# A mixture-of-experts kernel on one core: GpSimd's scatters and sends reordered and tied to TensorE's progress

## The chip, the core and the metric

The kernel runs on 1 core of a Trainium2 chip (trn2). The metric is the device time of one execution in microseconds (us). The median of three timed runs of the kernel before is 243.45 us (243.19 to 243.59). Differences under about 0.2%, some 0.5 us, can't be told from no change.

## The reference, in short

The input x is 16 sequences of 256 tokens with 128 features, 4096 tokens in all. Two sublayers follow each other, each with a layer norm ahead and a residual behind:

```python
x = x + attention(layernorm(x))     # 16 heads, scores (q.k)^2, causal, normalised by their sum, then @ Wo
x = x + moe(layernorm(x))           # softmax over 8 experts; a token's output is that of the higher-numbered
                                    # of its two best: relu((x * w) @ w1[e] + b1[e]) @ w2[e] + b2[e]
```

Since a later expert overwrites an earlier one, one expert counts for each token. So the kernel sorts the tokens by expert and runs each token through one expert of 128 x 512 x 128.

## The kernel before

**Attention.** The 16 sequences (`b` = 0 to 15; the last four are called `A, B, C, Z`) go through a pipeline: TensorE computes scores in three units per sequence (`score(b, u)`, counted by the semaphore `scored`), ScalarE squares them (`square`), GpSimd multiplies the diagonal blocks by a causal mask (`mask`), TensorE weighs the values (`weigh_first`, `weigh_second`), VectorE transposes and divides (`spread`, `divide`), TensorE projects (`project_o`), VectorE adds the residual.

**Routing.** Sequences are routed in pairs. VectorE works out each token's expert and its slot in a DRAM table of rows, `expert_rows` (`slots_ready` counts the pairs). GpSimd then writes 128 rows at a time to their slots with an indirect DMA, a *scatter* (`scatter(b, parts)`, L682 to L692; two halves per sequence, so 32 of them). Expert outputs are computed in 39 tiles of 128 rows, in two waves: the first 17 tiles hold tokens of the first six pairs only, so that the first wave can start once the scatters of sequences 0 to 11 have landed. The other 22 tiles wait until the eight scatters of `A, B, C, Z` have landed too, which come while the first wave is running.

**A tile** `t`: SyncE loads its rows from the table (`load_rows`, tile buffers `xr`, L450) and its expert's weights (`load_w1`, L445, buffers `w_t`). ScalarE normalises (`xw`, L603), TensorE transposes (L1275), ScalarE copies (`xwT`), TensorE makes the first products (`go_up`, 8 matmuls, counted by `up_done`), ScalarE and VectorE apply the relu (`hT`, L616 and L1195), TensorE makes the second products (`go_down`, 8 matmuls, two tiles later), VectorE adds them to `y_sb` (`end_y`, L1212, counted by `y_ready`). For the first eight tiles GpSimd fills `y_sb` with row plus bias ahead of that (`early_y`, L724), for the others VectorE does (`begin_y`, L1203). GpSimd *sends* the tile's 128 result rows to the output with an indirect DMA (`send_result`, L729). There are 20 buffers `xr` and 10 buffers `y_sb`: tile `t+10` begins its `y_sb`, and tile `t+20` its row load, only when the send of tile `t` has landed (`written`).

**Order.** Every engine works through its instructions in the order in which they are written, and an instruction that waits holds all behind it. SyncE waits for all first-wave scatters ahead of the first row load (L457), and for the last eight ahead of the second wave's first row load (L475). TensorE's order in the tile loop is `go_up(t)`, `go_down(t-2)`, transpose of tile `t+2`. In GpSimd's order the end of the attention, L763 to L769, has the last three scatters of the first wave just ahead of the three masks of `Z`; L770 to L781 hold the rest.

Of the kernel before, what the change touches and what calls it, by code (L numbers as in the profile page):

```python
# [13 lines left out]
def attention_moe_kernel(nc, x, Wq, Wk, Wv, Wo, gate_w, gate_b, w1, b1, w2, b2, out):  # L14
# [7 lines left out]
    NB, L, D = x.shape  # L22
    P = 128
    NTK = L // P
    H, F, HD = 16, 16, 8
    E, _, FF = w1.shape
    FC = FF // P
    TOK = NB * L
# [19 lines left out]
    UNITS = [[(0, 0), (0, 3), (0, 2)], [(0, 1), (1, 1)], [(1, 0), (1, 3), (1, 2)]]  # L48
    NU = len(UNITS)
    WIDTH = [sum(MEETS[c][1] - MEETS[c][0] for _, c in unit) for unit in UNITS]  # L50


# [15 lines left out]
    TILES = TOK // P + E - 1  # L68
# [13 lines left out]
    BEGUN = 8  # L82
# [6 lines left out]
    with ctx:  # L89
# [3 lines left out]
        def sem(name):  # L93
            return ctx.enter_context(nc.semaphore(name))
# [224 lines left out]
        up_done = sem("up_done")  # L319
# [20 lines left out]
        A, B, C, Z = range(NB - 4, NB)  # L340
# [46 lines left out]
        def experts(engine, w):  # L387

            engine.wait_ge(table_ready[w], 1)
            words = loaded(engine, expert_i[w][0:1, :], E ** PACK - 1)  # L390
            return [(words[t // PACK] >> (BITS * (t % PACK))) & (E - 1) for t in range(LENGTH[w])]
# [8 lines left out]
        def written(engine, t):  # L400

            if t >= 0:
                engine.wait_ge(y_out[t % Y], 16 * (t // Y + 1))
# [235 lines left out]
        def _(pool):  # L639
# [16 lines left out]
            def behind_scores(b, u):  # L656

                pool.wait_ge(scored, NU * b + u + 1)
# [15 lines left out]
            def norm2_root(k):  # L674
                pool.wait_ge(ln2_stats, PAIR * k + PAIR)
                nc.gpsimd.tensor_scalar_add(of_pair(ve2, k), of_pair(rows, k)[:, :, :, FACTOR],
                                            LN_EPS).then_inc(ln2_var, 1)
                pool.wait_ge(ln2_var, k + 1)
                nc.gpsimd.tensor_tensor(of_pair(rstd2, k), of_pair(ve2, k), minus_half[:, :, :],
                                        ALU.pow).then_inc(ln2_rstd, 1)  # L680

            def scatter(b, parts=range(NTK)):  # L682
                pool.wait_ge(slots_ready, b // PAIR + 1)
                if b % PAIR == 0 and 0 in parts:

                    reach = [min(-(-PT * P * k // (PADDED * P)), REGION // (PADDED * P)) for k in (b // PAIR, b // PAIR + 1)]
                    for i in range(*reach):
                        pool.wait_ge(pads_in[i], 16)
                for j in parts:
                    nc.gpsimd.indirect_dma_start(  # L690
                        out=region, out_offset=bass.IndirectOffsetOnAxis(ap=slot_i[:, b, j:j + 1], axis=0),
                        in_=rows[:, b, j, :], in_offset=None).then_inc(rows_out[b // (PAIR * EARLY)], 16)  # L692
# [28 lines left out]
            def early_y(t, e):  # L721
                pool.wait_ge(xr_in[t % XR], 16)
                written(pool, t - Y)
                nc.gpsimd.tensor_tensor(y_sb[t % Y][:, :], xr[t % XR][:, 0:D], b2_sb[:, bass.ds(e * D, D)],  # L724
                                        ALU.add).then_inc(y_early, 1)

            def send_result(t):
                pool.wait_ge(y_ready, t + 1)
                nc.gpsimd.indirect_dma_start(  # L729
                    out=out.rearrange("b l d -> (b l) d"),  # L730
                    out_offset=bass.IndirectOffsetOnAxis(ap=xr[t % XR][:, IDCOL:IDCOL + 1].bitcast(i32), axis=0),
                    in_=y_sb[t % Y][:, :], in_offset=None,
                    bounds_check=TOK - 1, oob_is_err=False).then_inc(y_out[t % Y], 16)
# [28 lines left out]
            mask(C, 2)  # L762
            behind_scores(Z, 0)  # L763
            scatter(NB - 6, [1])
            scatter(NB - 5, [0])
            behind_scores(Z, 1)
            scatter(NB - 5, [1])
            for u in range(NU):
                mask(Z, u)  # L769
            norm2_root(LAST - 1)  # L770
            e = experts(pool, 0)
            for t in range(3):
                early_y(t, e[t])
            norm2_root(LAST)
            for t in range(TILES):
                if t + 3 < BEGUN:
                    early_y(t + 3, e[t + 3])
                if t in (3, 5):
                    for b in (A, B) if t == 3 else (C, Z):
                        scatter(b)  # L780
                send_result(t)  # L781

        @block.vector
# [788 lines left out]
```

## Time and profile before

| | us |
|---|---|
| median of 3 timed runs | 243.45 |
| the profiled execution | 244.7 |
| its span (first to last instruction) | 243.0 |
| around the span | 1.7 |
| PE busy | 227.6 (94%) |
| POOL (GpSimd) busy | 179.4 (74%) |
| ACT, DVE busy | 173.0 (71%), 171.6 (71%) |
| PE busy in 177 to 190 us | 13.00 of 13.00 |

Attention fills the span up to about 157 us; the tiles run from 159 us to the end. PE is TensorE's matmuls, PEld its weight loads, POOL is GpSimd, DVE is VectorE, ACT is ScalarE, SP or SPq is SyncE, which issues DMAs. Times within the span count from its start. "Idle before" is the time for which an engine stood still ahead of an instruction, and the arrow names what the profile takes to have released it. PEclk is the granted TensorE clock: 1.00 is 2.4 GHz, 0.50 is 1.2 GHz. Ends of matmuls are modelled.

### The profile page before, as it was taken

The numbers are of one execution on the slowest core, as the hardware profiler recorded it, in microseconds if no ns is written. First come the engines' busy times: TensorE is split into PE (matmuls) and PEld (weight loads), VectorE is DVE, ScalarE is ACT, GpSimd is POOL, SyncE is SP. The second block draws the span as 40 slices with busy tenths as digits, with TensorE's granted clock in tenths as the row PEclk, the third lists the DMA queues.
The fourth block names the chain that finished last, engine by engine and source line by source line (L and its number), as shares of the span: only waits on it lengthen the run. The fifth ranks groups of instructions, "written<-read, shape, count | busy, mean of one in ns | idle before, by whom it ended". The sixth has DMA issues, their size and how long they took to land.

```text
span 243.0 us, 9363 instructions
## 1 busy us (share of the span) xinstructions
PE 227.6 (94%) x3248; PEld 188.4 (78%) x3248; DVE 171.6 (71%) x709; ACT 173.0 (71%) x331; POOL 179.4 (74%) x188
## 2 busy tenths in 40 slices
PE   7898999999999999999999997679999999999992
PEld 2676777777776777777777765479999999999992
DVE  4894565887886887885984989649986556655561
ACT  2479879779888879879877865268768566766640
POOL 6677459559988988989987998925877777444554
PEclk9999999999999999999999999979999999999999
DMA  5799999999995000000000001575963589976310
GB/s 140 206 259 311 361 346 347 353 337 358 354 302 167 30 14 15 26 14 11 25 25 4 25 25 33 171 189 135 318 166 113 156 259 270 286 201 169 120 36 9
DMA packets 31710, 40.61 MB, mean 167 GB/s; under 512 B 3586, under 2 KB 24484, under 8 KB 31664
## 3 DMA queue, kind: packets, MB, share of 16 engines
q1 hardware_dynamic: 29392, 35.76, 48.8%
q0 software_dynamic: 2272, 4.25, 5.1%
q8 instruction: 27, 0.44, 0.8%
q14 instruction: 19, 0.16, 0.2%
HBM read 17.98 MB, written 22.48 MB: 166 GB/s over the span
## 4 chain that ended last, share of the span: by engine, by line
PE 73%; DVE 7%; ACT 7%; DMA 4%; issue 4%; POOL 3%; SPq 1%; DVEq 0%; POOLq 0%
PE sc L1272 32%; PE av L1272 23%; PE p L1272 16%; ACT scores L499 6%; PE p L1275 3%; DMA xr<-expert_rows 3%; POOL out L729 1%; POOL expert_rows L690 1%; DMA expert_rows<-rows,slot_i 1%; SPq L383 1%; DVE y_sb L1212 1%; DVE hT L1195 1%; DVE ntile_i L1036 0%; SPq L445 0%; ACT xw L603 0%
## 5 line engine op out<-in xcount | busy, mean ns | idle before, releaser
L499 ACT ACTIVATE scores<-sc 128x1792 f32<-128x1792 f32 (+1 forms) x48 | 76.5, 1593 | 25.8 <-PE sc L1272 25.3
L664 POOL TENSOR_TENSOR scores<-scores,causal 128x768 f32<-128x768 f32 (+1 forms) x48 | 78.5, 1644 | 18.9 <-ACT scores L499 18.4
L1272 PEld LDWEIGHTS sc<-q_sb,k_sb 32*128 32x128 f32 x1024 | 40.9, 185 | 20.9 <-ACT scores L499 13.7
L729 POOL DMA_INDIRECT out<-y_sb,xr x39 | 38.3, 982 | 23.1 <-DVE y_sb L1212 17.3
L1272 PE MATMUL sc<-q_sb,k_sb 32*128 32x64 f32 (+3 forms) x1024 | 50.9, 322 | 3.7 <-ACT scores L499 2.2
L1272 PE MATMUL sc<-xwT,w_t 128*128 128x128 f32 x312 | 42.6, 281 | 0.0
L616 ACT ACTIVATE hT<-sc,b_sb 128x128 f32<-128x128 f32 x92 | 28.1, 365 | 18.6 <-PE sc L1272 17.9
L1272 PE MATMUL av<-scores,v_ext 128*32 128x256 f32 (+3 forms) x1024 | 38.7, 301 | 1.9 <-POOL scores L664 1.6
L1272 PEld LDWEIGHTS sc<-xwT,w_t 128*128 128x128 f32 x312 | 39.0, 196 | 0.3 <-DMA w_t<-in_L_ffn_w 0.3
L690 POOL DMA_INDIRECT expert_rows<-rows,slot_i x32 | 32.5, 1017 | 7.0 <-issue 6.4
L1195 DVE TENSOR_SCALAR hT<-sc,b_sb 128x128 f32<-128x128 f32 x64 | 19.5, 346 | 24.7 <-PE sc L1272 23.7
L1272 PEld LDWEIGHTS av<-scores,v_ext 128*32 128x32 f32 x1024 | 25.5, 110 | 12.2 <-issue 4.5
L603 ACT ACTIVATE xw<-xr 128x128 f32<-128x128 f32 x39 | 19.2, 501 | 5.5 <-DMA xr<-expert_rows 5.4
L1272 PE MATMUL av<-w_sb,hT 128*128 x160 | 21.3, 277 | 0.0
L1272 PE MATMUL p<-w_sb,hT 128*128 x152 | 20.2, 276 | 0.0
L1272 PEld LDWEIGHTS av<-w_sb,hT 128*128 128x128 f32 x160 | 19.5, 192 | 0.2
L1272 PEld LDWEIGHTS p<-w_sb,hT 128*128 128x128 f32 x152 | 18.5, 192 | 0.1
L863 DVE STREAM_TRANSPOSE u_sb<-av 128x512 f32<-128x512 f32 x16 | 11.4, 712 | 8.7 <-PE av L1272 8.7
L1272 PE MATMUL p<-xnT,wq_sb 128*128 128x256 f32 x62 | 17.5, 403 | 0.0
L838 DVE TENSOR_SCALAR k_sb<-p,parity 128x512 f32<-128x512 f32 x15 | 11.3, 750 | 8.4 <-ACT k_sb L522 8.3
L1272 PE MATMUL p<-xnT,wk_sb 128*128 128x256 f32 x62 | 16.3, 385 | 0.6 <-DVE xnT L1101 0.5
L598 ACT COPY xwT<-p 128x128 f32<-128x128 f32 x39 | 10.5, 268 | 5.3 <-PE p L1275 4.0
(197 smaller groups left out, 335.1 us busy)
## 6 DMA issues: line engine op xcount, KB each, us to landing
expert_rows<-pad_rows SPq DMA_DIRECT2D x11, 1572.0 KB, 20.0
w_t<-in_L_ffn_w SPq DMA_DIRECT2D x39, 256.0 KB
xr<-expert_rows SPq DMA_DIRECT2D x39, 65.5 KB, 3.3
rows<-in_L_attn_hidden_states SPq DMA_DIRECT2D x16, 128.0 KB, 2.7
out<-y_sb,xr POOLq DMA_INDIRECT x39, 3.2
b_sb<-in_L_ffn_b SPq DMA_DIRECT2D x1, 512.0 KB, 6.0
expert_rows<-rows,slot_i POOLq DMA_INDIRECT x32, 2.5
wk_sb<-in_L_attn_Wk SPq DMA_DIRECT2D x1, 128.0 KB, 2.2
```

What stands on the lines that cost most here:

```text
L499: nc.scalar.activation(unit(b, u)[:, :, :], sc[:, :, 0:WIDTH[u]], ACT.Square, scale=Q_SCALE).then_inc(squared, 1)
L598: nc.scalar.copy(xwT[t % XWT][:, :], xw_bank[:, 0:P]).then_inc(xwT_ready, 1)
L603: nc.scalar.activation(xw[t % XW][:, :], xr[t % XR][:, 0:D], ACT.Identity, bias=xr[t % XR][:, MEAN:MEAN + 1], scale=xr[t % XR][:, FACTOR:F ...
L616: ins = nc.scalar.activation(hT[t % HT][:, c * P:(c + 1) * P], up_bank[t % 2][c // (FC // 2)][:, at:at + P], ACT.Relu, bias=b1_sb[:, bass. ...
L664: nc.gpsimd.tensor_tensor(own, own, not_after(own), ALU.mult).then_inc(masked, 1)
L690: nc.gpsimd.indirect_dma_start(out=region, out_offset=bass.IndirectOffsetOnAxis(ap=slot_i[:, b, j:j + 1], axis=0), in_=rows[:, b, j, :], i ...
L729: nc.gpsimd.indirect_dma_start(out=out.rearrange("b l d -> (b l) d"), out_offset=bass.IndirectOffsetOnAxis(ap=xr[t % XR][:, IDCOL:IDCOL + ...
L838: nc.vector.tensor_scalar(k_sb[b % 2][:, :, :, 1, :], by_chunk(p5[:, :]), parity[:, 1:2], None, ALU.mult).then_inc(k_ready[1], 1)
L863: nc.vector.transpose(u_sb[:, :, :, :, :].rearrange("p n g r w -> p g n (r w)"), av[:, :].rearrange("p (g n w) -> p g n w", g=NG, w=STRIP) ...
L1195: ins = nc.vector.tensor_scalar(hT[t % HT][:, c * P:(c + 1) * P], up_bank[t % 2][1][:, at:at + P], b1_sb[:, bass.ds(e * FC + c, 1)], 0.0, ...
L1272: return nc.tensor.matmul(o, lhsT=l, rhs=r, start=start, stop=stop)
L1275: return nc.tensor.transpose(o, i, ident[:, :])
```

## The change

Only GpSimd's list of instructions changes. The first half-scatter of sequence 11 moves behind the wait for the second scores of `Z`, to its other half. After `early_y` 0 to 2, the loop over results is written out: the sends of results 0 to 2 stay where they were, the eight scatters of `A, B, C, Z` no longer come four in a row but alternate with the sends of 3, 4 and 5 and with `early_y(7)`, and most have a wait ahead for the first products of a given tile (`behind_up(t)` waits until `go_up(t)` is done). Results 6 to 27 wait for the first products of a tile seven (result 6) to three (result 27) tiles further on; 28 to 38 have no such wait.

```diff
             scatter(NB - 6, [1])
-            scatter(NB - 5, [0])
             behind_scores(Z, 1)
-            scatter(NB - 5, [1])
+            scatter(NB - 5)
             for u in range(NU):
                 mask(Z, u)
...
             norm2_root(LAST)
-            for t in range(TILES):
-                if t + 3 < BEGUN:
-                    early_y(t + 3, e[t + 3])
-                if t in (3, 5):
-                    for b in (A, B) if t == 3 else (C, Z):
-                        scatter(b)
+
+            def behind_up(t):
+
+                pool.wait_ge(up_done, t + 1)
+
+            early_y(3, e[3])
+            send_result(0)
+            early_y(4, e[4])
+            send_result(1)
+            early_y(5, e[5])
+            send_result(2)
+            early_y(6, e[6])
+            behind_up(5)
+            scatter(A, [0])
+            early_y(7, e[7])
+            behind_up(6)
+            scatter(A, [1])
+            send_result(3)
+            behind_up(7)
+            scatter(B, [0])
+            send_result(4)
+            behind_up(8)
+            scatter(B, [1])
+            send_result(5)
+            scatter(C, [0])
+            behind_up(10)
+            scatter(C, [1])
+            behind_up(11)
+            scatter(Z, [0])
+            behind_up(12)
+            scatter(Z, [1])
+            for t in range(6, TILES):
+
+                if t < 28:
+                    behind_up(13 + 5 * (t - 6) // 6)
                 send_result(t)
```

## Rows read from the trace of the kernel before

**Rows 1.** The chain that ended last, by engine (page, part 4).

```profile
PE 73%; DVE 7%; ACT 7%; DMA 4%; issue 4%; POOL 3%; SPq 1%; DVEq 0%; POOLq 0%
```

**Rows 2.** That chain in time, 185 to 193 us: start, us, what.

```profile
185.98 2.41 DMA expert_rows<-rows,slot_i
...
188.62 3.14 DMA xr<-expert_rows
...
192.33 0.33 PE p L1275
```

**Rows 3.** PE timeline: start, us, engine, line, operation, count, idle before and releaser.

```profile
187.20 1.06 PE L1272 MATMUL p<-w_sb,hT 128*128 x8
188.10 0.27 PE L1275 MATMUL p<-ident,xw 128*128 128x128 f32 x1
188.21 1.06 PE L1272 MATMUL sc<-xwT,w_t 128*128 128x128 f32 x8
...
190.99 1.06 PE L1272 MATMUL p<-w_sb,hT 128*128 x8
192.33 0.33 PE L1275 MATMUL p<-ident,xw 128*128 128x128 f32 x1 [0.28 <-ACT xw L603]
```

**Rows 4.** GpSimd (POOL) timeline, 165 to 189 us.

```profile
165.71 0.31 POOL L676 TENSOR_SCALAR ve<-rows 128x4 f32<-128x4 f32 x1 [5.61 <-DVE rows L895]
...
174.15 0.99 POOL L690 DMA_INDIRECT expert_rows<-rows,slot_i  x1 [0.16 <-issue]
...
179.23 0.99 POOL L729 DMA_INDIRECT out<-y_sb,xr  x1 [0.30 <-DVE y_sb L1212]
...
180.88 1.00 POOL L729 DMA_INDIRECT out<-y_sb,xr  x1 [0.17 <-issue]
...
185.98 0.96 POOL L690 DMA_INDIRECT expert_rows<-rows,slot_i  x1 [0.30 <-issue]
```

**Rows 5.** What releases that queue: DVE and PE timelines.

```profile
178.71 0.19 DVE L1003 SCALAR_TENSOR_TENSOR slot_i<-chosen,late_small 128x4 int32<-128x4 f32 x1
...
184.41 1.06 PE L1272 MATMUL sc<-xwT,w_t 128*128 128x128 f32 x8
```

**Rows 6.** GpSimd timeline, around 90 us and from 149 us.

```profile
89.97 1.01 POOL L690 DMA_INDIRECT expert_rows<-rows,slot_i  x1 [0.26 <-PE sc L1272]
...
149.04 0.96 POOL L690 DMA_INDIRECT expert_rows<-rows,slot_i  x1 [0.30 <-issue]
150.31 0.96 POOL L690 DMA_INDIRECT expert_rows<-rows,slot_i  x1 [0.31 <-issue]
151.29 4.82 POOL L664 TENSOR_TENSOR scores<-scores,causal 128x768 f32<-128x768 f32 x3
```

**Rows 7.** PE and DVE timelines, 148 to 164 us.

```profile
148.84 0.93 PE L1272 MATMUL sc<-q_sb,k_sb 32*128 32x192 f32 x16
...
159.05 0.30 PE L1275 MATMUL p<-ident,xw 128*128 128x128 f32 x1 [1.59 <-ACT xw L603]
...
162.87 1.11 PE L1272 MATMUL p<-wo_sb,oT 128*128 128x136 f32 x4
...
159.59 0.45 DVE L879 STREAM_TRANSPOSE oT<-o_sb 128x256 f32<-128x256 f32 x1
```

**Rows 8.** First row loads: SyncE timeline, then landing times of the scatters (line L690).

```profile
154.18 0.85 SPq L450 DMA_DIRECT2D xr<-expert_rows  x2
...
DMA to landing us min/median/max: 2.3/2.5/7.5
```

**Rows 9.** Stretches A:B, length, busy of five engines, granted clock (PEclk), DMA share, GB/s.

```profile
157.40:160.80 3.40, 1.36 (x14) 1.17 (x10) 2.83 (x10) 1.80 (x5) 1.35 (x4) 1.00 0.72 165
...
160.90:164.20 3.30, 3.30 (x17) 3.30 (x16) 0.41 (x2) 2.31 (x8) 0.00 (x0) 0.50 0.75 218
```

**Rows 10.** A weight-load group, busy, idle before, releaser (part 5); sends to landing (part 6).

```profile
L1272 PEld LDWEIGHTS sc<-xwT,w_t 128*128 128x128 f32 x312 | 39.0, 196 | 0.3 <-DMA w_t<-in_L_ffn_w 0.3
...
out<-y_sb,xr POOLq DMA_INDIRECT x39, 3.2
```

## The prediction

> **What bounds the kernel now.** The views were read in this order: shares of the chain of waits, that chain in time, then each engine's timeline around the two places that the edits touch, then the granted clock. TensorE is 73% of the chain [rows 1]; the reader is to see in the rest where something else comes in between. In the tiles TensorE is the pace: two tiles are 188.21 - 184.41 = 3.80 us apart, 1.90 a tile [rows 3, 5]. The one gap on the chain after 177 us that GpSimd makes is the start of the second wave: the last of the eight late scatters starts at 185.98, SyncE's row load follows at 188.62, the rows are there at 191.76, ScalarE normalises, and TensorE's transpose of tile 17 starts at 192.33 [rows 2]. The transpose of tile 15 came 188.10 - 187.20 = 0.90 behind the start of the matmuls ahead of it; tile 17's would have come at 190.99 + 0.90 = 191.89 and came at 192.33, so 0.44 us is lost there already [rows 3]. No cover is left at this place: what comes later in GpSimd's queue comes later on TensorE by as much.
>
> The first wave's start is the second place: SyncE's first row load goes out at 154.18 [rows 8], and TensorE's first transpose follows at 159.05 after 1.59 us idle [rows 7].
>
> **The change part by part.**
>
> *1. The queue ahead of the last late scatter.* From the first scatter of A at 174.15 to the second of Z at 185.98 [rows 4] the old order has nine steps from one indirect DMA to the next: four scatters, send 3, `early_y(7)`, send 4, four scatters. Without `early_y` between, a step is 1.27 us (150.31 - 149.04) [rows 6]; with it, 180.88 - 179.23 = 1.65 [rows 4]. Sum 8 x 1.27 + 1.65 = 11.81, and the rows give 11.83. The new order up to that scatter has send 3, send 4 **and send 5**, with `early_y(7)` after the first scatter: ten steps, 9 x 1.27 + 1.65 = 13.08, so the last scatter starts at 187.23 instead of 185.98. That is +1.25 to +1.27 us; I take **+1.27**, the price of one more indirect DMA.
>
> Do the new waits add to it? Products of tile 12 are done at 184.41 + 1.06 = 185.47 [rows 5], and the queue gets to the scatter behind them at 187.23 - 0.30 = 186.9. Tile 11 (183.6, at 1.90 a tile) stands against 185.7, tile 10 (181.7) against 184.4, tile 8 (177.9) against 180.6; earlier ones have more. All are done when GpSimd gets there, since it is the queue that is late. The slots of C and Z are there at 178.9 [rows 5] and the queue gets to C at 183.1; VectorE has result 5 in its order ahead of these slots, so send 5 waits for nothing either. What a satisfied wait costs has no row of its own: the nearest is a scatter that a matmul released, 0.26 us idle [rows 6] against 0.16 after plain work [rows 4], so 0 to 0.1 each, 0 to 0.7 for seven. I take 0, since the waits are over while the DMA ahead is being issued. `early_y(7)` costs the same in both places. A wait that did bind would hold the scatters queued behind it, and with them SyncE's row loads.
>
> *2. What this does to the second wave.* From the last scatter's start to the row load is 2.64 us, then 3.14 to land, then normalising [rows 2]; none of the three is touched. So the transpose of tile 17 moves from 192.33 to 193.60, and TensorE stands for 0.44 + 1.27 = 1.71 us. ScalarE waits for the same rows, with the relu of tile 15 queued behind, just as now. After that TensorE is the pace to the end, so the 1.27 stays. Anything that TensorE alone loses before 191 us is swallowed by this wait; only what moves GpSimd's queue counts. That queue starts at 165.71 after 5.61 us idle, released by VectorE's statistics of Z [rows 4], which follow Z's output projection at 162.87 [rows 7]: it moves with the first wave's start.
>
> *3. The half-scatter that is moved.* The second scores of Z end at 148.84 + 0.93 = 149.77 [rows 7]. With 0.26 to 0.30 for the start, the moved scatter begins at about 150.05 instead of 149.04, its other half at 151.3 instead of 150.31, and the masks of Z at 152.3 instead of 151.29 [rows 6]: everything on GpSimd is 1.0 us later. What hides it:
> - SyncE: 151.3 + 2.64 = 153.96 for the row load, against 154.18 now, where it is bound by its weight loads and register loads [rows 8]. Cover 0.22. If the scatter lands late beside those weight loads, the excess shows. Scatters land in 2.5 us (median) [rows 8], sends among traffic in 3.2 [rows 10]; so 0 to 0.7 - 0.22 = 0.5 us. I take 0.
> - TensorE: the last weighing of Z ends at 159.05 - 1.59 = 157.46, then 158.5, still 0.55 ahead of the transpose that waits for rows [rows 7].
> - VectorE: Z's quotient is turned by 159.59 + 0.45 = 160.04, then 161.0; the projection that needs it starts at 162.87 [rows 7]. Cover 1.8.
>
> *4. The clock around the first wave's start.* From 157.4 to 160.8 TensorE is busy for 1.36 of 3.40 us at a granted 1.00; from 160.9 to 164.2 it is busy throughout and is granted 0.50, 1.2 GHz [rows 9]. At 2.4 GHz those 3.30 us of matmuls would be 1.65. The change moves 1.0 us of weighing into the idle stretch (1.36 becomes about 2.4) and takes it from the stretch before. The low clock may go away (at most -1.65, less what ScalarE's steps take anyway), or come some microseconds earlier, where masks and rows set the pace, and stretch the last weighing from 1.0 to 2.0 us against a cover of 0.55 (+0.5). The nearest row is one fall of the clock in this region in both kernels, which then costs less where work waits for others: I take **-0.3**, with -1.65 and +0.5 as ends.
>
> *5. Sends 6 to 27 later.* Send 6 follows the last scatter at 188.5. Later ones wait for a tile three to seven further on. `y_sb` is used again ten tiles on, so at least three tiles, 5.7 us, are left for the wait's end, the issue and 3.2 us to landing [rows 3, 10]; row loads reuse after twenty tiles. Result 27 goes some 1 us later than now, and with 1.27 a send against 1.90 a tile the queue has caught up two results later: nothing at the end. 0. The thinner sends may speed up loads: TensorE's wait for weights is 0.3 in all [rows 10], so 0 to -0.3.
>
> *Sum:* +1.27 - 0.3 = +0.97 (ends: +1.27 - 1.65 - 0.3 = -0.7, and +1.27 + 0.7 + 0.5 + 0.5 = +3.0). The profiled execution, span 243.0 plus 1.7 around it, would go from 244.7 to 245.7. It stands 1.25 over the median of the timed runs; the difference carries over: 243.45 + 0.97 = **244.4 us**, with 243.9 to 245.0 as this case's own range.
>
> **The rivals.**
>
> *R1, not slower: the low clock disappears.* Place: 160.9 to 164.2. For it: the stretch ahead of the fall gets fuller. Against it: a new hole opens before (TensorE has nothing between the last scores of Z and the masks that come 1.0 us later). Price: about 1.1 of the 1.65, passed on to GpSimd's queue by the output projection of Z. 243.45 + 1.27 - 1.1 = 243.6 us; it decides from 0.8 us on, and past 1.65 with faster loads the kernel would be faster, 242.9.
>
> *R2, slower still: the clock falls in the second wave's wait.* TensorE stands 1.71 us there, more than the 1.59 that came ahead of the fall at 160.9 [rows 7, 9]. Against it: its work on both sides of this wait is dense. Price up to 1.65: 243.45 + 0.97 + 1.65 = 246.1 us. By the Trainium skill, TensorE: Matmul & The Clock Gate, section "HAM oscillation — how this bites in real kernels", a TensorE that waits for a DMA between bursts of matmuls starts the next burst at the low clock. The trace agrees for the pause before the first wave: 1.59 us idle, then 0.50 from 160.9.
>
> *R3, slower: the first row load waits for the moved scatter.* Price 0.5 on both waves, since GpSimd's queue follows: 244.4 + 0.5 = 244.9, and with no gain by the clock 245.2 us. Cover is thin (0.22) but there.
>
> *R4, the sends' thinning is worth more than 0.3,* or a gain is missing from the sum: faster without the clock, 242.9 us. Nothing on the chain shows a send in front of a load.
>
> **How the numbers follow.** Forecast 0.60 (0.05 of it within 0.2%), R1 0.20 (0.14 within, 0.06 faster), R2 0.10, R3 0.07, R4 0.03 (faster). Within 0.2%, some 0.5 us, is about what a measurement of this kernel can't tell from no change. Faster 0.09, same 0.19, slower 0.72. The range leaves out R1's far end and most of R2: 243.1 to 245.7 us.
>
> **What would show it.** Right: the second scatter of Z starts some 1.3 us later relative to the start of the late scatters, all steps at 1.27 and send 5 ahead; the transpose of tile 17 idle by about 1.7 us, released by ScalarE; masks of Z from 152.3; the first row load still near 154.2. Wrong: gaps of over 0.30 ahead of the late scatters (waits that bind), a granted 0.50 after 193 us (R2), no 0.50 between 150 and 165 us (R1), or a transpose of tile 17 that waits less than now.

## The result and the profile after

After the change the kernel takes 245.87 us (median of 13 runs, 243.84 to 247.79) against 243.45 us for the kernel before on the same chip (13 runs, 241.31 to 245.76): a ratio of 1.0098, 95% interval 1.0067 to 1.0129, or +2.4 us with 1.6 to 3.1. Ratios leave out executions more than 1.5% above the fastest of their kernel, medians do not. Slower was forecast, but by 0.97 us; the measured median lies 0.2 us above the range. The profiled execution took 245.75 us at a span of 244.0, close to its timed median. That of before took 244.7, 1.25 over its own. So the two profiles differ by 1.05 us where the medians differ by 2.4, and the profile alone hides part of what the forecast got wrong.

The first place of the edits is the queue of GpSimd. From its timeline in the kernel after (start, us, engine, line, operation, tile, idle before and its releaser): the two half-scatters of sequence 11, the masks of Z, the first of the late scatters, send 5 and the last two of the late scatters.

```profile
150.64 0.96 POOL L690 DMA_INDIRECT expert_rows<-rows,slot_i  x1 [1.35 <-PE sc L1300]
151.91 0.96 POOL L690 DMA_INDIRECT expert_rows<-rows,slot_i  x1 [0.30 <-issue]
152.89 4.81 POOL L664 TENSOR_TENSOR scores<-scores,causal 128x768 f32<-128x768 f32 x3
...
174.82 0.99 POOL L690 DMA_INDIRECT expert_rows<-rows,slot_i  x1 [0.16 <-issue]
...
182.87 0.98 POOL L729 DMA_INDIRECT out<-y_sb,xr  x1 [0.30 <-issue]
...
186.69 0.96 POOL L690 DMA_INDIRECT expert_rows<-rows,slot_i  x1 [0.31 <-issue]
187.95 0.95 POOL L690 DMA_INDIRECT expert_rows<-rows,slot_i  x1 [0.30 <-issue]
```

Two things are to be seen. From the first to the last late scatter it is now 187.95 - 174.82 = 13.13 us, where it was 11.83 [rows 4]: one more DMA, with no gap over 0.31. And the first late scatter itself starts at 174.82 instead of 174.15.

Both places on TensorE's timeline of the kernel after (same columns):

```profile
151.90 1.10 PE L1300 MATMUL sc<-q_sb,k_sb 32*128 32x256 f32 x24 [1.57 <-ACT scores L499]
154.85 2.36 PE L1300 MATMUL av<-scores,v_ext 128*32 128x256 f32 x32 [1.84 <-POOL scores L664]
157.14 1.28 PE L1300 MATMUL p<-wo_sb,oT 128*128 128x136 f32 x4
158.35 2.36 PE L1300 MATMUL av<-scores,v_ext 128*32 128x256 f32 x32
160.64 0.38 PE L1303 MATMUL p<-ident,xw 128*128 128x128 f32 x1
...
191.70 1.06 PE L1300 MATMUL p<-w_sb,hT 128*128 x8
193.12 0.33 PE L1303 MATMUL p<-ident,xw 128*128 128x128 f32 x1 [0.37 <-ACT xw L603]
```

The weighings of Z (`av<-scores`, 32 matmuls) take 2.36 us each; 32 of the same size take 1.29 at 148.17. The first transpose of the tiles comes at 160.64 with no wait for rows, while it waited 1.59 us for them at 159.05 before [rows 7]. The transpose of tile 17 waits again, but for 0.37 us only.

Three stretches of that kernel (length, busy time of PE, PEld, DVE, ACT and POOL, granted clock, share of the DMA engines, GB/s) say why the weighings are long:

```profile
154.50:160.20 5.70, 5.35 (x68) 3.48 (x68) 1.98 (x13) 1.13 (x3) 5.01 (x7) 0.50 0.82 228
160.60:166.00 5.40, 4.43 (x38) 4.02 (x35) 4.39 (x16) 3.81 (x14) 0.45 (x1) 0.98 0.64 179
190.00:193.00 3.00, 2.76 (x25) 2.57 (x23) 1.82 (x7) 1.31 (x4) 2.15 (x3) 1.00 0.39 115
```

TensorE is granted 0.50, 1.2 GHz, through both weighings of Z and the projection between them; before, the low stretch began at about 161 us, beside the first tiles [rows 9]. Around the second wave's wait it is 1.00.

### The profile page after: what moved, and what is told of

It reads as the page before. It is cut to its first block, busy times and chain, and to the rows that moved or that the text cites. A ratio compares the mean times of both kernels' runs of the same rounds, so it can differ in the third digit from the quotient of the medians.

```text
span 244.0 us, 9392 instructions
## 1 busy us (share of the span) xinstructions
PE 229.1 (94%) x3248; PEld 188.5 (77%) x3248; DVE 171.6 (70%) x709; ACT 173.1 (71%) x331; POOL 179.4 (74%) x188
## 4 chain that ended last, share of the span: by engine, by line
PE 75%; ACT 6%; issue 6%; POOL 6%; DVE 5%; DMA 2%; DVEq 0%; POOLq 0%; SPq 0%
PE sc L1300 31%; PE av L1300 25%; PE p L1300 17%; ACT scores L499 5%; PE p L1303 3%; POOL out L729 2%; POOL expert_rows L690 2%; DMA expert_rows<-rows,slot_i 1%; POOL scores L664 1%; DMA xr<-expert_rows 1%; DVE y_sb L1240 0%; DVE hT L1223 0%; DVE u_sb L891 0%; ACT xw L603 0%; DVE stats L919 0%
## 5 line engine op out<-in xcount | busy, mean ns | idle before, releaser
L1300 PEld LDWEIGHTS sc<-q_sb,k_sb 32*128 32x128 f32 x1024 | 41.2, 185 | 21.4 <-ACT scores L499 14.0
L1300 PE MATMUL av<-scores,v_ext 128*32 128x256 f32 (+3 forms) x1024 | 40.6, 312 | 2.2 <-POOL scores L664 1.8
L1300 PE MATMUL sc<-xwT,w_t 128*128 128x128 f32 x312 | 41.6, 276 | 0.0
L690 POOL DMA_INDIRECT expert_rows<-rows,slot_i x32 | 32.6, 1018 | 8.0 <-issue 5.6
L1300 PEld LDWEIGHTS sc<-xwT,w_t 128*128 128x128 f32 x312 | 37.9, 192 | 0.5 <-DMA w_t<-in_L_ffn_w 0.5
L1300 PEld LDWEIGHTS av<-scores,v_ext 128*32 128x32 f32 x1024 | 26.5, 113 | 12.9 <-issue 6.7
```

Source lines behind the costliest of these rows:

```text
L690: nc.gpsimd.indirect_dma_start(out=region, out_offset=bass.IndirectOffsetOnAxis(ap=slot_i[:, b, j:j + 1], axis=0), in_=rows[:, b, j, :], i ...
L1300: return nc.tensor.matmul(o, lhsT=l, rhs=r, start=start, stop=stop)
```

## Experiments

Ratios are those of the timed runs against the kernel before in the same series; before itself had medians of 243.66, 243.01 and 242.65 us in the three series that timed it, so times of different series are not compared. The intervals reach 0.25 to 0.44% to either side, more than the 0.2% named at the start.

For the profiles, one table measures everything from the start of the third scores of Z on TensorE. Even this point varies, from 150.05 to 152.75 us over these sixteen profiles, for no reason that the edits give, and taking it as zero removes that. T0 is TensorE's first transpose of the tiles, A0 and Z1 are the starts of the first and the last late scatter on GpSimd, T16, T17 and T22 are the transposes of those tiles, and the last column is the stretch granted 0.50, to about 1 us. All are worked out from the timelines. The rows are named as the experiments are below; r1 and r3 are the kernel before, r2 and r4 the kernel after, once more.

| kernel | T0 | A0 | Z1 | T16 | T17 | T22 | end | at 0.50 |
|---|---|---|---|---|---|---|---|---|
| before | 7.70 | 22.80 | 34.63 | 38.64 | 40.98 | 51.12 | 91.65 | 9 to 13 |
| before, r1 | 7.56 | 21.65 | 33.47 | 37.49 | 39.48 | 49.46 | 89.90 | none |
| before, r3 | 7.40 | 22.30 | 34.13 | 38.14 | 40.05 | 50.40 | 90.92 | 9 to 13 |
| after | 8.74 | 22.92 | 36.05 | 38.80 | 41.22 | 51.62 | 92.10 | 2 to 9 |
| after, r2 | 8.45 | 22.65 | 35.78 | 38.54 | 42.70 | 53.00 | 93.50 | 1 to 8 |
| after, r4 | 8.05 | 22.64 | 35.78 | 38.52 | 40.75 | 50.84 | 91.32 | 3 to 7 |
| e1, first edit alone | 8.54 | 22.67 | 34.52 | 38.51 | 40.43 | 51.22 | 91.74 | 1 to 8 |
| e2, late part alone | 7.03 | 22.73 | 35.86 | 38.62 | 42.46 | 52.65 | 94.15 | 8 to 11 |
| e3, send 5 behind | 8.45 | 22.64 | 34.50 | 38.54 | 40.46 | 51.11 | 91.65 | 1 to 8 |
| e4, no waits | 8.74 | 22.86 | 36.02 | 38.75 | 42.51 | 52.96 | 93.46 | 2 to 9 |
| e5, e1 with fill | 7.45 | 21.51 | 33.34 | 37.35 | 39.47 | 50.04 | 90.55 | none |
| e6, before with fill | 7.32 | 21.39 | 33.22 | 37.24 | 39.25 | 50.44 | 90.91 | none |
| e8, after with fill | 7.45 | 21.52 | 34.66 | 37.42 | 39.75 | 50.01 | 90.49 | none |
| e7, late scatters first | 7.60 | 23.66 | 32.94 | 39.50 | 41.40 | 50.88 | 91.32 | 7 to 13 |
| e9, e7 with fill | 7.31 | 21.38 | 30.76 | 37.22 | 39.11 | 48.59 | 89.08 | none |
| e10, e9 with first edit | 7.45 | 21.52 | 30.91 | 37.36 | 39.26 | 48.74 | 89.26 | none |

**The change cut in two.** e1 is the kernel before with the first edit alone; e2 is the kernel after with that edit undone.

```diff
 # e1, from before
-            scatter(NB - 5, [0])
             behind_scores(Z, 1)
-            scatter(NB - 5, [1])
+            scatter(NB - 5)
```

> Only the first edit (sequence 11's first half-scatter behind the second scores of Z); the rest as before. Theory Q (the 2.4 us are the last late scatter, one indirect DMA later): the masks of Z move by 1.0 to 1.6 us into cover, so 243.5 us, within 0.3 of before. Theory C (the 2.4 us come from the first wave's start: masks 1.6 us later, and a low TensorE clock that now falls into the last weighings ahead of the first tile): 244.5 to 245.9 us, with the first transpose of a tile near 160.6 in the span instead of 159.05, and the late scatters moved by what the first wave moved.

> Only the second part (late scatters between sends 3 to 5, waits on first products, results 6 to 27 later); the first edit undone. Theory Q: +1.27 us or more, 244.7 to 245.9 us, with the second scatter of Z starting 13.1 us behind the first of A instead of 11.8. Theory C: at most what the row load of tile 17 doesn't make good, 243.5 to 244.2 us. Sum rule: e1's and e2's differences from before should add up to about 2.4.

e1 took 1.0035 [1.0004 to 1.0066], e2 1.0038 [0.9999 to 1.0078]: +0.85 and +0.93 us, together 1.8 of the 2.4. By the medians of all runs it is +1.25 and +1.65, together 2.9, so the two parts add up to the whole within the noise, and e2's interval just takes in no change. The first edit, to which the forecast gave a gain of 0.3, costs by itself. In e1's profile Z1 lies 11.85 us behind A0, the spacing of before; what grew is T0, to 8.54. The stretch of the weighings in e1 (columns as above):

```profile
154.00:160.00 6.00, 4.79 (x59) 3.10 (x63) 2.64 (x16) 1.97 (x3) 5.76 (x7) 0.50 0.66 171
```

So the early fall of the clock comes with the first edit alone; e2 has it where the kernel before has it, 8 to 11 us behind the scores, and a T0 of 7.03. (The profiled execution of e2 took 248.7 us, 3.4 over its median.)

**Send 5, and the waits.** In e3 the kernel after sends result 5 behind the last late scatter; e4 is the kernel after without any `behind_up`.

```diff
 # e3, from after
             scatter(B, [1])
-            send_result(5)
             scatter(C, [0])
...
             scatter(Z, [1])
+            send_result(5)
 # e4, from after: the seven in front of scatters, and in the loop
-                if t < 28:
-                    behind_up(13 + 5 * (t - 6) // 6)
                 send_result(t)
```

> The changed kernel with send 5 put behind the last late scatter, so that one indirect DMA less stands ahead of it. Theory Q: the second scatter of Z starts 11.8 us behind the first of A again, unless its wait for tile 12 binds, and the time falls by 0.4 to 1.3 us, to 244.6 to 245.5. Theory C: the time stays at 245.9 within 0.3.

> The changed kernel's order of instructions without any wait for first products (the seven ahead of scatters and those of results 6 to 27). If these waits cost nothing, as the prediction has it: 245.9 us within 0.3, late scatters at the same times. Rival W (the waits or the thinned sends cost time): 243.5 to 245 us, with shorter gaps ahead of the late scatters or an earlier end of the span after 194 us.

e3 took 1.0044 [1.0015 to 1.0074], e4 1.0117 [1.0073 to 1.0160]. First and last late scatter on GpSimd's timeline of e3, with send 5 behind, and then of e4:

```profile
173.99 0.99 POOL L690 DMA_INDIRECT expert_rows<-rows,slot_i  x1 [0.16 <-issue]
...
185.85 0.96 POOL L690 DMA_INDIRECT expert_rows<-rows,slot_i  x1 [0.30 <-issue]
187.12 0.98 POOL L729 DMA_INDIRECT out<-y_sb,xr  x1 [0.31 <-issue]
```

```profile
175.40 0.99 POOL L690 DMA_INDIRECT expert_rows<-rows,slot_i  x1 [0.16 <-issue]
...
188.56 0.95 POOL L690 DMA_INDIRECT expert_rows<-rows,slot_i  x1 [0.30 <-issue]
```

11.86 us with send 5 behind, 13.16 without the waits against 13.13 with them. The seven waits ahead of scatters hold nothing. Those ahead of results 6 to 27 do hold sends back (1.12 us ahead of the one at 195.26 in the kernel after), and taking all of them away gains nothing that can be measured. Moving one send takes 0.0098 - 0.0044 = 0.54% off, 1.3 us, with some 0.3 to 2.4 by the two intervals.

**Is it the clock?** Four single executions, two of each kernel, and then a *fill*: extra matmuls on TensorE in the stretch around Z's weighings, with three waits that place them, so that it stands less there. They write to PSUM banks that nothing reads.

```diff
 # e5, from e1; e8 the same from after; e6 from before, with counts 2, 3, 2, 6
             score(Z, 1)
+            pe.wait_ge(x2_ready, B + 1)
+            pe.wait_ge(v_ready, NB)
+            stay_busy(2, p5[:, :])
             score(Z, 2)
+            stay_busy(7, p5[:, :])
             weigh_first(Z)
             project_o(C)
+            pe.wait_ge(left_ready, 1)
+            stay_busy(2, p6[:, :])
             weigh_second(Z)
+            stay_busy(2, p6[:, :])
```

> The kernel before, unchanged, for another profile. Theory C: the profile that the prediction read is one of two kinds; in others no low clock falls between 150 and 165 us, and the first late scatter starts about 21.4 us behind the third scores of Z instead of 22.8. If the low clock is there each time, the first edit can't have cost by it.

> The changed kernel, unchanged. Theory C: the low clock again between the third scores of Z and the first tile, first late scatter at 22.9 us behind these scores. Theory Q: last late scatter 13.1 us later; from it to the transpose of tile 17 about 6 us, as in the other profiles, where the first profile had 5.2.

> The kernel before, unchanged, a second draw of the clock's state; the same numbers are expected as for r1.

> The changed kernel, unchanged, a second draw of the clock's state; the same numbers are expected as for r2.

> The first edit alone, with matmuls on a bank that nobody reads put into TensorE's waits between the second scores of Z and the first tile (2, 7, 2 and 2 of them, nothing else changed; their output is never used). Theory C (the first edit costs by the low TensorE clock): mean granted clock of a run 0.997 or more instead of 0.99, no stretch at 0.50 between 150 and 165 us, and 242.7 to 243.4 us, so the 0.8 to 1.2 us of the first edit are gone. Theory M (it costs because masks and rows come 1.0 to 1.6 us later, whatever the clock): 244.3 to 245 us.

> The kernel before with such matmuls in the same waits (2, 3, 2 and 6). Theory C: mean clock near 1.000 in nearly all runs and 242.5 to 243.1 us, the time of the runs of before that had no low clock (242.9); a difference from e5 below 0.4 us. Theory M: the same here, but e5 stays 1 us or more above it.

> The changed kernel with the matmuls of e5. Theory C and Q together: the first edit's part goes, send 5's part stays: 1.0 to 1.5 us above e6, 243.8 to 244.4 us. If the clock is all of the 2.4 us: within 0.4 of e6. If it is none: 245.5 to 246.

The single executions gave 243.38 (r1) and 243.45 us (r3) for the kernel before, 246.62 (r2) and 244.04 us (r4) for that after. They show that one profile was not enough. In r1 (columns as above) the kernel before is granted the full clock throughout this region:

```profile
157.00:161.00 4.00, 2.11 (x38) 1.60 (x30) 2.96 (x12) 1.80 (x5) 2.10 (x4) 1.00 0.70 188
161.00:166.00 5.00, 4.48 (x40) 4.28 (x39) 3.07 (x13) 4.12 (x17) 1.00 (x2) 1.00 0.75 199
```

Its A0 is 21.65, against 22.80 and 22.30 in the two profiles of before with the low stretch. The mean granted clock of every timed execution agrees: before has a median of 0.996 over 29 executions, five of them at 1.000 (0.993 in the profile the forecast was made from), and after has a median of 0.983 over 15, none above 0.993. Over all series the value is either 0.993 or lower, or 0.995 or higher, and in all sixteen profiles the fall is there with the low value and not with the high one. The kernel before has the low value in 42 of 87 executions, the kernels with the first edit and no fill (after, e1, e3, e4) in 44 of 45, the five with fill in none of 60. Of the executions that enter the ratios, those of before with the low value took 0.5 to 1.0 us more in the mean than the others of their series.

With the fill, e5 took 0.9982 [0.9950 to 1.0013], e6 1.0002 [0.9973 to 1.0030] and e8 1.0014 [0.9989 to 1.0038]. The last two stretches are e5's and e8's:

```profile
153.00:158.00 5.00, 4.47 (x73) 2.32 (x73) 2.20 (x10) 1.07 (x3) 4.76 (x6) 1.00 0.81 238
```

```profile
150.00:158.00 8.00, 6.96 (x103) 3.83 (x103) 5.36 (x27) 3.54 (x4) 7.60 (x7) 1.00 0.53 148
```

All five kernels with fill are granted 1.00 there, and their A0 is 21.4 to 21.5. From e1 to e5 the ratio falls by 0.53% (1.3 us), from the kernel after to e8 by 0.84% (2.0 us), each with about 0.4% to either side, while on the kernel before the fill changes nothing that can be measured. e1 and e5 were timed in different series, as were the kernel after and e8, each against before in its own. What is left of the change at a steady clock, e8 against e6, is 0.12% or 0.3 us with the intervals about 0.4% to either side: less than the 1.44 us by which Z1 is later. Nominally that is the branch of the expectation in which the clock is all of the 2.4 us, and not the 1.0 to 1.5 us that were expected to stay, but 1.2 us lies still inside the interval. In e6's profile the row load went out 3.64 us behind the start of the last scatter, in e8's 2.75, and T17 came only 0.5 us earlier in e6 than in e8. Whether that is so in most executions is open.

**The other way round.** If sends ahead of the late scatters cost, taking out the two that the kernel before has should gain. e7 does only that; e9 adds e6's fill, e10 e5's fill and the first edit.

```diff
 # e7, from before
-                if t + 3 < BEGUN:
+                if t < 4:
                     early_y(t + 3, e[t + 3])
-                if t in (3, 5):
-                    for b in (A, B) if t == 3 else (C, Z):
-                        scatter(b)
+                if t == 3:
+                    scatter(A)
+                    scatter(B)
+                    early_y(7, e[7])
+                    scatter(C)
+                    scatter(Z)
                 send_result(t)
```

> The kernel before with all eight late scatters ahead of sends 3 and 4 (the other way than the change). Theory Q: the second scatter of Z starts about 2.6 us earlier, near 183.4 on the time axis of before, the transpose of tile 17 waits for nothing, and 0.4 to 1.0 us are gained: 242.6 to 243.2 us. If the queue isn't what the second wave waits for: 243.7 within 0.2.

> The kernel before with all eight late scatters ahead of sends 3 and 4 (as e7) and the matmuls of e6 in TensorE's waits (2, 3, 2, 6). Both theories together: e7's gain stays (0.6% under before) and the runs with a low clock between 150 and 165 us go, so 0.6 to 1.0% under before; if the clock is worth nothing on top, the ratio of e7, 0.994 within 0.003.

> As e9, with the first edit as well and the matmuls of e5 (2, 7, 2, 2). Theory C: once the clock is held up, the first edit costs nothing, so within 0.3% of e9, both under before and under the changed kernel. If the later masks cost something by themselves: 0.3% or more above e9.

e7 took 0.9941 [0.9913 to 0.9969], 241.68 us against 243.01: the version that beats both. First and last late scatter on its GpSimd timeline, and then TensorE's timeline, with the transposes of tiles 16, 17 and 22:

```profile
174.44 0.99 POOL L690 DMA_INDIRECT expert_rows<-rows,slot_i  x1 [0.16 <-issue]
...
183.72 0.96 POOL L690 DMA_INDIRECT expert_rows<-rows,slot_i  x1 [0.30 <-issue]
```

```profile
190.28 0.27 PE L1278 MATMUL p<-ident,xw 128*128 128x128 f32 x1
...
191.28 1.06 PE L1275 MATMUL p<-w_sb,hT 128*128 x8
192.18 0.27 PE L1278 MATMUL p<-ident,xw 128*128 128x128 f32 x1
...
201.66 0.27 PE L1278 MATMUL p<-ident,xw 128*128 128x128 f32 x1
```

9.28 us between the scatters instead of 11.83, and the transpose follows without a wait, although the clock fell in this execution too and its A0 is the latest of the table. e9 took 0.9979 [0.9948 to 1.0011] and e10 0.9994 [0.9956 to 1.0031], medians 241.69 and 242.26 us. On top of e7 the fill gains nothing measurable: 0.6 to 1.0% under before was expected of e9, it came out 0.2% under and not clear of no change, and whether the fill itself takes time is open. With both in place the first edit costs nothing measurable, 0.15% with about 0.5% to either side.

## Why the prediction was right or wrong

**Step 1, the queue, held.** 13.13 us against a forecast of 13.08, send 5 ahead of the last scatter, gaps of 0.30, waits ahead of the scatters that hold nothing (e4). e3 prices the send at 1.3 us where 1.27 was taken, but anything from 0.3 to 2.4 would agree with it.

**Step 2, the second wave, held in its mechanism but not in its picture.** T17 was to stand 1.71 us. It stood 0.37 in the first profile after, 2.11 in r2 and 0.17 in r4, which is less than the 0.28 before and so one of the prediction's own signs of being wrong. From Z1 to T17 the forecast took a constant, 6.35 us [rows 2]; over all profiles in which T17 waits it is 5.0 to 6.9. On the chain of waits of the kernel after, and then of r2 (start, us, what):

```profile
187.95 2.58 DMA expert_rows<-rows,slot_i
...
190.77 1.78 DMA xr<-expert_rows
...
193.12 0.33 PE p L1303
```

```profile
187.18 4.17 DMA expert_rows<-rows,slot_i
...
191.59 1.94 DMA xr<-expert_rows
...
194.10 0.33 PE p L1303
```

The scatter lands in 2.58 us in one execution of this kernel and in 4.17 in another. The row load was 3.14 us in the profile of before and is 1.78 and 1.94 here. Each of these alone is as large as the effect that was forecast, so no pair of single profiles could have shown it.

Read over six tiles instead of one, and over all profiles, the queue's part does show. From T16 to T22 the three kernels with the late scatters first take 11.38 us each, which is six times the pace of 1.90. The seven profiles with two sends ahead of the last scatter take 12.0 to 13.2, 12.55 in the mean, and the five with three sends, besides e2's, 12.3 to 14.5, 13.28 in the mean. So a send more goes with some 0.7 us there and two fewer with a gain of some 1.2, though the groups with two and three sends overlap. For the kernel before, TensorE's timeline has these two transposes at:

```profile
189.99 0.27 PE L1275 MATMUL p<-ident,xw 128*128 128x128 f32 x1
...
202.47 0.27 PE L1275 MATMUL p<-ident,xw 128*128 128x128 f32 x1
```

That is 12.48 us, 1.10 above the pace: 0.44 at T17 (0.09 and 0.01 in r1 and r3) and the rest in tiles 18 to 22. The sentence that TensorE is the pace to the end after T17 was therefore wrong, and e7 could gain more than the wait at T17 alone.

**Step 3, the moved half-scatter, held on GpSimd and SyncE, not on TensorE.** The masks start at 152.89, 0.99 us behind the start of the third scores; before it was 151.29 [rows 6], 0.06 ahead of them: 1.05 later, where 1.0 was forecast. The first row load went out at 154.77, 2.87 us behind the third scores, against 154.18 - 151.35 = 2.83 before [rows 8]. But the cover of 0.55 us on TensorE was counted at 2.4 GHz. With weighings of 2.36 us instead of 1.29 it is gone, and T0 comes 1.04 us later in the profile after, 0.35 and 0.75 us later in r4 and r2, against the first profile of before.

**Step 4, the clock around the first wave's start, is the step that failed.** The forecast took -0.3: one fall of the clock in this region in both kernels, costing less after. The sign was wrong. A0 carries the price into GpSimd's queue: its mean over the three profiles of after is 22.74, over those of before 22.25, so +0.5; e1, timed, gives +0.85 (0.1 to 1.6). That the low clock may "come some microseconds earlier" and "stretch the last weighing" had been seen, with an end of +0.5, but not taken. Two readings misled. The low stretch of before was taken for a property of the kernel, while r1 has none and the run clocks differ; after the first edit every profile without fill has it, for 3 to 7 us. And an execution that stood 1.25 over its timed median was carried over ("the difference carries over"), when it was itself a dear case of before: that the forecast of 245.7 us for the profiled execution met 245.75 was luck, and the median, which mixes executions with and without the fall, moved by 2.4.

With +0.5 to +0.85 in place of -0.3 the forecast's sum is 1.8 to 2.1, inside the measured 1.6 to 3.1. The three profiles of each kernel differ by 1.5 us in the span's end, counted from the third scores (92.31 against 90.82). The table splits that: up to T16 it is +0.53 (38.62 against 38.09), mostly the clock, since with fill the same stretch differs by 0.18 (e8 against e6); from T16 to T22 it is +0.96, the queue, where 1.27 was forecast; from T22 to the end all six take 40.4 to 40.5. So these six profiles show no third place that differs. Whether the rest up to the timed 2.4 is one or the spread is not settled.

**Step 5, the later sends, held**: e4, which has none of them held back, differs from the kernel after by less than the intervals (1.0117 against 1.0098).

**The rivals.** R1 did not come: no profile of the kernel after is without the low clock. R2 did not either. TensorE's clock at the second wave in r2, on either side of the 2.11 us that it stood (columns as above):

```profile
190.00:194.00 4.00, 1.99 (x18) 1.80 (x16) 1.63 (x7) 0.81 (x3) 2.76 (x3) 1.00 0.35 91
194.00:200.00 6.00, 5.76 (x46) 5.39 (x47) 2.20 (x8) 4.06 (x14) 1.94 (x2) 1.00 0.80 231
```

1.00 on both sides. The Trainium skill, TensorE: Matmul & The Clock Gate, section "HAM oscillation — how this bites in real kernels", has a TensorE that waits for a DMA between bursts of matmuls start the next one at the low clock. The traces agree only in part: at the first wave of the kernel after TensorE stood for masks and not for a DMA (1.84 us idle, then 0.50), and at its second it stood longer, for rows, and went on at 1.00, where the work on both sides was dense. In the kernel before, where the prediction saw agreement, r1 stood 1.45 us ahead of the first transpose and no fall came. R3 did not come: the first row load of the kernel after was not late (2.87 to 2.88 us behind the third scores in its three profiles). In e1's profile it did wait 0.7 us for the moved scatter, but T0 there came right behind the last weighing, so this cost nothing at that place. R4 did not come: the kernel after was not faster, and e4 prices the thinner sends at nothing measurable.

## What to carry to other kernels

Before a price is put on a stretch whose clock is low, look whether the low clock is there in every execution: take several profiles, compare the profiled time and mean clock with those of the timed runs, and treat an execution that stands far off its median as one case of a mixture, not as a constant offset. A small hole opened ahead of a stretch that is already thin can cost through the clock what the hole alone does not; here matmuls that keep the engine busy showed it, and removed it, though on the kernel before they gained nothing measurable. On a queue that issues its DMAs one after another, those that gate the next wave go ahead of those that nobody waits for yet: one send in front of them cost 1.3 us here (0.3 to 2.4), and moving two behind them gained 1.4 (0.8 to 2.1), after which the wave waited no more. Both figures are without fill; with it neither step was clear of the noise.

## What was not expected of the hardware

Whether the clock falls in the stretch ahead of the first wave differs from execution to execution of the same kernel (it fell in 42 of 87 of the kernel before, by their mean clock; A0 21.65 without the fall, 22.30 and 22.80 with it). And SyncE's row load follows the start of the last late scatter, the same transfer each time, by 2.5 to 2.8 us in eight of the thirteen profiles in which ScalarE waits for the rows of tile 17, and by 3.6 to 4.4 in the others, with 2.82 and 4.41 for the same kernel (after and r2); why was not found.
